# Making the transposed one-hot matrices on ScalarE, and holding the expanded tables as three bf16 parts

## The chip, the cores and the metric

The kernel runs on one core of one Trainium2 chip. The metric is the device time of one execution in microseconds (us); less is better. The core has five engines that run side by side and wait for each other through semaphores: TensorE (PE in the profile, with its weight loads as PEld), VectorE (DVE), ScalarE (ACT), GpSimd (POOL) and SyncE (SP). Transfers run on 16 DMA engines.

## The reference, cut to what matters

A graph of 3125 nodes with 256 features and 53125 edges goes through four layers, each with a normalisation ahead and a residual sum behind: a sum over neighbours, one with a weight block for each of 8 edge types, a transformer layer and a graph-attention layer. The last two are what the change touches. For each edge they form a score in each of 8 heads from a value of the edge's target and a value of its source, take the softmax over all edges of one target, and sum the sources' rows by it:

```python
# layer 2: a 256-wide query of the target against the key of the source
scores = jnp.einsum('ehd,ehd->eh', Q[dst], K[src]) * SCALE
...
out = jnp.zeros((n, H, D), msg.dtype).at[dst].add(msg)   # msg = V[src] * softmax weight
# layer 3: one number for each head of the target, one of the source
e = jax.nn.leaky_relu(s1[:, src] + s2[:, dst], ALPHA)
```

## The kernel before

Edges are sorted by target and cut into 464 tiles of 128 edges, one edge for each partition; a tile holds edges of one block of 128 targets. Four tiles are a group, so there are 116 groups, and eight groups are one pass of the hardware loop.

`attend` (L1095) does an attention layer, once as t2 (layer 2, 256 columns of query for each target) and once as t3 (layer 3, 8 numbers for each target). For each group it does this:

- **Gather.** GpSimd gathers the sources' rows from a table in memory, four indirect transfers for each group (L1202), into one of eight slots of `rows`. A slot is free when the sums of the group eight earlier are done.
- **Compare.** SyncE loads the group's target numbers, repeated on all partitions (`bl`, L1182). VectorE compares them with the partition's number (L1315) and so makes `oht`, a matrix of 128 targets by 512 edges with a one where the edge has that target.
- **Expand.** TensorE multiplies `oht` by the block's table (L1214), which puts each edge's query (t2) or target number (t3) into `pE`. All operands are fp32, and an fp32 product is two weight loads and two products in the records: eight of each for a group.
- **Score.** VectorE multiplies gathered keys by the expanded queries (L1393) and sums each head's 32 products (L1396); in t3 it only adds (L1399).
- **One-hot and weighting.** ScalarE makes the one-hot matrix `oh` for the sum in two passes, the absolute distance (L1298) and relu(1 - distance) (L1302). VectorE multiplies the gathered values by the softmax weights (L1425).
- **Sum.** TensorE multiplies `oh` by the weighted rows (L1241, two sums of two tiles), and VectorE adds the two sums into `acc` (L1416).

After every four groups comes a softmax step over 512 edges: a transpose (L1225), a copy on ScalarE (L1277), two scans on VectorE (L1367, L1370), a chain of small operations on one partition (L1328 to L1353), then exponentials on ScalarE, a transpose back (L1258) and a copy (L1289) into the weights `pcols`. Four groups with one such step are called a cycle here, and the groups of a cycle 0 to 3; the scan L1367 falls into group 0 and the copy L1289 into group 1.

Every engine runs its own list in the order in which `work(it, k)` writes it. VectorE's list for a group is: compare for the next group, softmax part, score of this group, add of the sums of the group six earlier, softmax chain, weighting of the group five earlier. TensorE's list is: transposes, sums, softmax products, expansion of the next group. ScalarE's is: softmax part, then `oh` for the group four earlier.

`layer2_in` (L795) makes the tables for t2: TensorE multiplies one block of nodes after the other by three weight matrices, ScalarE copies keys and values out, VectorE copies the query into `table` (L817). `layer3_in` (L827) does the same for t3, where ScalarE copies the 8 target numbers into `table` (L855).

Of the kernel before, what the change touches and what calls it, by code (L numbers as in the profile page):

```python
# [20 lines left out]
P = 128  # L21
# [56 lines left out]
def build(nc, x, src, dst, edge_type_8, edge_weight, L0_gnn_weight, L1_gnn_weight, L2_gnn_Wq, L2_gnn_Wk,  # L78
# [4 lines left out]
    def dram(name, shape):  # L83
        return nc.dram_tensor(name, shape, F32, kind="Internal").ap()
# [4 lines left out]
    ldst_seq = dram("ldst_seq", [ET * P])  # L89
# [7 lines left out]
    with top:  # L97
# [25 lines left out]
        table = sb(top, "table", [NP, NTP, D])  # L123
# [5 lines left out]
        weight = sb(top, "weight", [P, ET])  # L129
        rel_idx = sb(top, "rel_idx", [P, ET + 2 * LONG], I32)  # L130
# [5 lines left out]
        srcq = sb(top, "srcq", [P, ET])  # L136
        srcd = sb(top, "srcd", [P, ET])
        spare = sb(top, "spare", [P, G0])
        tri = sb(top, "tri", [P, P])
        rstd = sb(top, "rstd", [NP, NTP])  # L140
        nmr = sb(top, "nmr", [NP, NTP])

# [132 lines left out]
        def constants_and_edges(w0, s_w0, s_zero):  # L275

            with ExitStack() as c:
# [27 lines left out]
                seqt = sb(c, "seqt", [ET // 4, 3, 4, P])  # L305
                blank_block = sb(c, "blank_block", [1, P, 4])
# [88 lines left out]
                with nc.Block() as block:  # L395
# [11 lines left out]
                    def _(act):  # L407
                        act.wait_ge(s_sq, 1)
                        nc.scalar.activation(rstd[:, :], rstd[:, :], ACT.Sqrt).then_inc(s_sq, 1)
                        for k, seq in ((1, ldst_seq), (2, src_seq)):  # L410
                            act.wait_ge(s_trc, k + 1)
                            for i in range(4):
                                act.dma_start(seq[i * q * P:(i + 1) * q * P].rearrange("(p e) -> p e", e=P),
                                             seqt[:, k, i, :]).then_inc(s_seq, 16)
# [57 lines left out]
                    def _(dve):  # L472
# [83 lines left out]
                        for k in range(3):  # L556
                            dve.wait_ge(s_tr, k + 1)
                            v.tensor_copy(seqt[:, k, :, :], p_tr[0:q, :, :]).then_inc(s_trc, 1)
# [236 lines left out]
        def layer2_in():  # L795
            with ExitStack() as c:
                wt = sb(c, "w2", [P, 2, 3 * D])
# [10 lines left out]
                def put(who, eng, it, s, pO, made, taken, stored):  # L808
# [16 lines left out]
        def layer3_in():  # L825
            with ExitStack() as c:
# [20 lines left out]
                def put(who, eng, it, s, pO, made, taken, stored):  # L847
                    if who == "act":
# [6 lines left out]
                        nc.scalar.activation(table[:, bass.ds(it * 2 + s, 1), 0:H].rearrange("p t f -> p (t f)"),  # L855
# [239 lines left out]
        def attend(tag, table_of, front, floor=None, scale=1.0, slope=None):  # L1095
# [8 lines left out]
            with ExitStack() as c:  # L1104
                bl = sb(c, tag + "bl", [NP, 4, GA * P])
                oht = sb(c, tag + "oht", [NP, 2, GA * P])
# [3 lines left out]
                sc = sb(c, tag + "sc", [P, 2, H, LONG])  # L1110
                oh = sb(c, tag + "oh", [P, 4, GA, NP])
# [21 lines left out]
                 prob_made, probs_turned, pcols_made, factor_made, factors_spread, step, swept, raised, bent, turning, blank) = (  # L1133
# [3 lines left out]
                     "prob_made probs_turned pcols_made factor_made factors_spread step swept raised bent turning blank").split())  # L1137
# [37 lines left out]
                with nc.Block() as block:  # L1175
# [32 lines left out]
                    def _(pe):  # L1208
                        def expand(it, k):
# [52 lines left out]
                        pe.wait_ge(blank, 5)  # L1262
# [3 lines left out]
                    def _(act):  # L1266
                        def work(it, k):
                            c4, s = k % 4, k // 4 - 1
                            at = s % 2
                            if c4 == 0 and exists(it, k - 4):  # L1270
# [34 lines left out]
                        act.wait_ge(blank, 5)  # L1305
# [342 lines left out]
```

## Time and profile before

| | us |
|---|---|
| median of three timed runs | 3881.45 (3881.03 to 3882.03) |
| the profiled execution | 3892.17 |
| its span, first to last instruction | 3890.5 |
| t2, `attend` of layer 2 | about 1935 to 2770 of the span |
| t3, `attend` of layer 3 | about 3060 to 3865 of the span |

The profiled execution is the one whose instructions are shown. Over the whole span PE is busy 64%, PEld 46%, DVE 54%, ACT 27% and POOL 57%, but the stages have different limits, so a share over the span says little of one stage. A row of the trace names an engine, the line of the kernel, the operation, what it writes and reads (out<-in), how often, its time, and in brackets how long the engine had stood idle before it and what ended that.

### The profile page before, as it was taken

How to read it: one execution, taken by the hardware profiler on the slowest of the kernel's cores; microseconds unless marked ns; L12 is line 12 of the kernel's file. 1: busy time of each engine (PE TensorE's matmuls, PEld its weight loads, DVE VectorE, ACT ScalarE, POOL GpSimd, SP SyncE). 2: the span in 40 equal slices, each digit the busy share in tenths (PEclk: the TensorE clock that was granted, in tenths of full speed). 3: DMA queues.
4: the chain of work that ended last, by engine and by line, in shares of the span. 5: the costliest groups of instructions: out<-in, count | busy, mean ns of one | idle time of the engine just before them, and what ended most of it. 6: DMA issues, size and time to landing. Idle time of an engine off the chain costs nothing. (4 is left out here: it accounts for less than half of the span.)

```text
span 3890.5 us, 49305 instructions
## 1 busy us (share of the span) xinstructions
PE 2504.5 (64%) x8908; PEld 1801.8 (46%) x8909; DVE 2116.7 (54%) x4813; ACT 1042.6 (27%) x2703; POOL 2207.6 (57%) x1878
## 2 busy tenths in 40 slices
PE   1666666666437555554777777777654677777874
PEld 0444444444213333333455555555454456666663
DVE  5444444444253333344378888888645355555555
ACT  0422222222112000000323333333354333333332
POOL 1288888888701777775066666666000366666661
PEclk9966666666569777777878888888887677666666
DMA  6377777777665333334277777677100345544543
GB/s 209 60 101 104 101 102 102 102 103 100 89 208 218 104 104 105 104 105 88 79 225 205 203 202 203 195 206 190 30 0 6 117 131 137 138 132 128 133 129 62
DMA packets 268682, 492.02 MB, mean 126 GB/s; under 512 B 50195, under 2 KB 157293, under 8 KB 265310
## 3 DMA queue, kind: packets, MB, share of 16 engines
q0 software_dynamic: 149504, 310.86, 38.9%
q1 hardware_dynamic: 117534, 179.30, 14.9%
q10 hardware_dynamic: 1600, 1.40, 0.1%
q14 instruction: 33, 0.27, 0.0%
q8 instruction: 11, 0.18, 0.0%
HBM read 373.88 MB, written 117.50 MB: 126 GB/s over the span
## 5 line engine op out<-in xcount | busy, mean ns | idle before, releaser
L993 POOL DMA_INDIRECT partial<-msg,idx x464 | 753.7, 1624 | 238.1 <-ACT msg L975 110.5
L1202 POOL DMA_INDIRECT t3rows<-wh_table,t3idx x464 | 498.5, 1074 | 495.4 <-DVE t3idx L1428 245.4
L1202 POOL DMA_INDIRECT t2rows<-kv_table,t2idx x464 | 488.8, 1054 | 385.0 <-issue 168.8
L1046 POOL DMA_INDIRECT g1msg<-rel_table,g1idx x464 | 440.9, 950 | 323.0 <-DVE g1idx L1083 181.9
L1059 PE MATMUL g1pM<-g1msg,g1oh 128*128 128x256 f32 x928 | 332.8, 521 | 270.9 <-DMA g1msg<-rel_table,g1idx 225.8
L956 PE MATMUL pE<-table,join 128*128 x928 | 405.3, 607 | 107.5 <-ACT join L969 105.0
L1241 PE MATMUL t3pM<-t3rows,t3oh 128*128 128x264 f32 x928 | 381.3, 580 | 87.4 <-DVE t3rows L1425 86.0
L1059 PEld LDWEIGHTS g1pM<-g1msg,g1oh 128*128 128x128 f32 x928 | 228.9, 258 | 374.8 <-issue 206.4
L1241 PE MATMUL t2pM<-t2rows,t2oh 128*128 128x264 f32 x928 | 294.6, 472 | 110.0 <-DVE t2rows L1425 109.8
L956 PEld LDWEIGHTS pE<-table,join 128*128 128x128 f32 x928 | 233.0, 294 | 238.1 <-issue 217.5
L1241 PEld LDWEIGHTS t3pM<-t3rows,t3oh 128*128 128x128 f32 x928 | 252.6, 285 | 159.9 <-issue 76.2
L949 PE MATMUL pJ<-same,ohw 128*128 128x128 f32 x928 | 181.3, 355 | 190.1 <-DVE ohw L922 189.5
L1072 DVE TENSOR_TENSOR acc<-acc,g1pM 128x256 f32 x232 | 97.7, 421 | 363.3 <-PE g1pM L1059 345.8
L1241 PEld LDWEIGHTS t2pM<-t2rows,t2oh 128*128 128x128 f32 x928 | 201.6, 226 | 171.4 <-issue 110.9
L949 PEld LDWEIGHTS pJ<-same,ohw 128*128 128x128 f32 x928 | 153.5, 250 | 259.0 <-DVE ohw L922 256.6
L1214 PE MATMUL t2pE<-table,t2oht 128*128 x928 | 258.4, 429 | 18.9 <-DVE t2oht L1315 15.4
L933 DVE TENSOR_TENSOR idx<-where,spare 128x4 int32<-128x4 f32 x116 | 18.8, 162 | 446.2 <-DMA partial<-msg,idx 446.0
L975 ACT ACTIVATE msg<-pE 128x256 f32<-128x256 f32 x464 | 178.3, 384 | 309.9 <-PE pE L956 302.4
L1214 PEld LDWEIGHTS t2pE<-table,t2oht 128*128 128x128 f32 x928 | 202.1, 224 | 58.0 <-issue 24.4
L1416 DVE TENSOR_TENSOR acc<-acc,t3pM 128x264 f32 x232 | 99.5, 429 | 228.0 <-PE t3pM L1241 212.3
L617 ACT ACTIVATE rstd<-rstd 128x26 f32<-128x26 f32 x5 | 1.1, 225 | 757.1 <-DVE rstd L155 757.1
L1214 PEld LDWEIGHTS t3pE<-table,t3oht 128*128 128x128 f32 x928 | 166.3, 259 | 32.8 <-issue 23.2
(337 smaller groups left out, 4165.3 us busy)
## 6 DMA issues: line engine op xcount, KB each, us to landing
bs<-src_seq SPq DMA_DIRECT2D x116, 256.0 KB, 4.0
t2bl<-ldst_seq SPq DMA_DIRECT2D x116, 256.0 KB, 4.9
t3bl<-ldst_seq SPq DMA_DIRECT2D x116, 256.0 KB, 4.1
rel_table<-ry SPq DMA_DIRECT2D x26, 1024.0 KB
partial<-acc SPq DMA_DIRECT2D x4, 3328.0 KB, 23.3
part<-partial SPq DMA_DIRECT2D x4, 3200.0 KB, 25.0
partial<-msg,idx POOLq DMA_INDIRECT x464, 4.5
g1msg<-rel_table,g1idx POOLq DMA_INDIRECT x464, 2.8
```

Of the source, the lines that this page charges most:

```text
L933: v.tensor_tensor(idx[:, q % R0, :], where[:, :], spare[:, :], ALU.add).then_inc(idx_made, 1)
L949: ins = nc.tensor.matmul(pJ[q % 2][:, i * P:(i + 1) * P], ohw[:, q % 2, i, :], same[:, q % 2, i, :], start=True, stop=True)
L956: nc.tensor.matmul(pE[n % 2][:, 0:D], join[:, q % 2, i * P:(i + 1) * P], table[:, bass.ds(own[i], 1), :], start=True, stop=True).then_inc( ...
L975: nc.scalar.activation(msg[:, q % R0, i, :], pE[n % 2][:, 0:D], ACT.Copy).then_inc(messaged, 1)
L993: nc.gpsimd.indirect_dma_start(partial, bass.IndirectOffsetOnAxis(ap=idx[:, q % R0, i:i + 1], axis=0), msg[:, q % R0, i, :], None, compute ...
L1046: nc.gpsimd.indirect_dma_start(msg[:, q, i, :], None, rel_table, bass.IndirectOffsetOnAxis(ap=idx[:, q, i:i + 1], axis=0)).then_inc(filled ...
L1059: nc.tensor.matmul(product(q, i // 2), oh[:, q * G + i, :], msg[:, q, i, :], start=i % 2 == 0, stop=i % 2 == 1).then_inc(summed, 1)
L1072: v.tensor_tensor(at, at, product(q, pair).unsqueeze(1), ALU.add).then_inc(added, 1)
L1202: nc.gpsimd.indirect_dma_start(rows[:, k, i, :], None, table_of, bass.IndirectOffsetOnAxis(ap=idx[:, k, i:i + 1], axis=0)).then_inc(gather ...
L1214: ins = nc.tensor.matmul(pE[k % 2][:, i * front:(i + 1) * front], oht[:, k % 2, i * P:(i + 1) * P], table[:, bass.ds(own[i], 1), 0:front], ...
L1241: nc.tensor.matmul(product(g, i // 2), oh[:, g % 4, i, :], rows[:, g, i, front:wide], start=i % 2 == 0, stop=i % 2 == 1).then_inc(summed, 1)
L1416: v.tensor_tensor(a, a, product(k - LAG, pair).unsqueeze(1), ALU.add).then_inc(added, 1)
```

## The change

The compare goes from VectorE to ScalarE and becomes two passes: `away` is the absolute distance between the edge's target number and the partition's number, and `oht` is relu(1 - away). In ScalarE's list it stands first in a group, ahead of the softmax part. Both matrices and the loaded target numbers are bf16 now (small whole numbers, exact in it), so `bl` is half as many bytes.

The table that is expanded is held as three bf16 parts, high, middle and low, whose sum is the fp32 value; TensorE multiplies `oht` by each and adds the three in `pE`, so a tile has three bf16 products in place of one fp32 product. The parts are made by four VectorE operations: in `layer2_in` for each block of nodes as it comes, for t3 once at the start of `attend`. There TensorE and ScalarE wait for `ready`, which VectorE raises behind that. The remaining lines move tiles that only some layers need into shorter lifetimes, so that the parts have room.

```diff
...
+        def split(go, parts, of, rest, let_go=None):
+
+            v = nc.vector
+            hi, mid, lo = parts
+            go(v.tensor_copy(hi, of))
+            go(v.tensor_tensor(rest, of, hi, ALU.subtract))
+            if let_go is not None:
+                let_go()
+            go(v.tensor_copy(mid, rest))
+            go(v.tensor_tensor(lo, rest, mid, ALU.subtract))
...
-                        nc.vector.tensor_copy(table[:, bass.ds(it * 2 + s, 1), :].rearrange("p t f -> p (t f)"),
-                                              pO[s][0:NP, 2 * D:3 * D]).then_inc(taken[s], 1)
+                        n = [0]
+
+                        def go(ins):
+                            n[0] += 1
+                            ins.then_inc(s_split, 1)
+                            eng.wait_ge(s_split, it * 8 + (s * 4 + n[0]))
+                        split(go, [a[:, bass.ds(it * 2 + s, 1), :].rearrange("p t f -> p (t f)") for a in q_parts],
+                              pO[s][0:NP, 2 * D:3 * D], rest[:, :], lambda: eng.sem_inc(taken[s], 1))
...
-                        nc.scalar.activation(table[:, bass.ds(it * 2 + s, 1), 0:H].rearrange("p t f -> p (t f)"),
+                        nc.scalar.activation(s2[:, bass.ds(it * 2 + s, 1), :].rearrange("p t f -> p (t f)"),
...
-                bl = sb(c, tag + "bl", [NP, 4, GA * P])
-                oht = sb(c, tag + "oht", [NP, 2, GA * P])
+                bl = sb(c, tag + "bl", [NP, 4, GA * P], BF16)
+                oht = sb(c, tag + "oht", [NP, 2, GA * P], BF16)
+                rest = sb(c, tag + "rest", [NP, NTP, front]) if whole_of is not None else None
...
+                away = sb(c, tag + "away", [NP, GA * P], BF16)
...
-                                ins = nc.tensor.matmul(pE[k % 2][:, i * front:(i + 1) * front], oht[:, k % 2, i * P:(i + 1) * P],
-                                                       table[:, bass.ds(own[i], 1), 0:front], start=True, stop=True)
+                                for j, part in enumerate(parts):
+                                    ins = nc.tensor.matmul(pE[k % 2][:, i * front:(i + 1) * front], oht[:, k % 2, i * P:(i + 1) * P],
+                                                           part[:, bass.ds(own[i], 1), :], start=j == 0, stop=j == 2)
...
+                        def compare(it, k):
+                            act.wait_ge(bl_in[k % 4], it * 32 + (16 * (k // 4) + 16))
+                            need(act, oht_made, NA, it, k)
+                            nc.scalar.activation(away[:, :], bl[:, k % 4, :], ACT.Abs, scale=-1.0, bias=iota_p[:, :]
+                                                 ).then_inc(away_made, 1)
+                            act.wait_ge(away_made, it * NA + (k + 1))
+                            need(act, expanded, NA, it, k - 1)
+                            nc.scalar.activation(oht[:, k % 2, :], away[:, :], ACT.Relu, scale=-1.0, bias=ones[:, 0:1]
+                                                 ).then_inc(oht_made, 1)
...
+                            if exists(it, k + 1):
+                                compare(it, k + 1)
...
-                        def compare(it, k):
-                            dve.wait_ge(bl_in[k % 4], it * 32 + (16 * (k // 4) + 16))
-                            need(dve, expanded, NA, it, k - 1)
-                            v.tensor_scalar(oht[:, k % 2, :], bl[:, k % 4, :], iota_p[:, :], None, ALU.is_equal
-                                            ).then_inc(oht_made, 1)
...
-                            if exists(it, k + 1):
-                                compare(it, k + 1)
...
+                        if whole_of is not None:
+                            go = Link(dve, blank)
+                            go.n = 5
+                            split(go, [a[:, :, :] for a in parts], whole_of[:, :, :], rest[:, :, :])
+                        dve.sem_inc(ready, 1)
...
```

What this does to the order of the instructions is shown at three places. The first is VectorE's list in t2, from the score of a group 1 to that of a group 2, before and then after (`t2prod` and `t2sc` are the score, `t2rows` the weighted rows, `t2oht` the compare's matrix).

```order
L1396 TENSOR_REDUCE t2sc<-t2prod 128x4x8
L1425 TENSOR_TENSOR t2rows<-t2rows,t2pcols 128x4x264
L1315 TENSOR_SCALAR t2oht<-t2bl,iota_p 128x512
L1393 TENSOR_TENSOR t2prod<-t2rows,t2pE 128x1024
L1394 COPY t2idx<-src_idx 128x4
```

```order
L1430 TENSOR_REDUCE t2sc<-t2prod 128x4x8
L1459 TENSOR_TENSOR t2rows<-t2rows,t2pcols 128x4x264
L1427 TENSOR_TENSOR t2prod<-t2rows,t2pE 128x1024
L1428 COPY t2idx<-src_idx 128x4
L1430 TENSOR_REDUCE t2sc<-t2prod 128x4x8
```

The compare between the weighting and the next score is gone; nothing else of VectorE's list moved.

The second is ScalarE's list in t2 behind the copy of the softmax weights (`t2pcols`), from a group 1 to a group 2, before and then after (`t2dist` and `t2oh` are the two passes of the one-hot for the sum, `t2away` and `t2oht` those of the new compare).

```order
L1298 ACTIVATE t2dist<-iota_f,ldst 128x128
L1301 REGISTER_ALU
L1302 ACTIVATE t2oh<-t2dist,ones 128x512
L1298 ISA
L1298 ACTIVATE t2dist<-iota_f,ldst 128x128
```

```order
L1340 ACTIVATE t2dist<-iota_f,ldst 128x128
L1343 REGISTER_ALU
L1344 ACTIVATE t2oh<-t2dist,ones 128x512
L1300 ACTIVATE t2away<-t2bl,iota_p 128x512
L1302 REGISTER_ALU
L1304 ACTIVATE t2oht<-t2away,ones 128x512
L1340 ISA
L1340 ACTIVATE t2dist<-iota_f,ldst 128x128
```

Between the one-hot of one group and that of the next stand two passes over 512 columns that were not there.

The third is TensorE's list in t2, the expansion of two tiles, before and then after (`t2pE` takes the expanded queries; `query_hi`, `query_mid` and `query_lo` are the three parts).

```order
L1214 ISA
L1214 MATMUL t2pE<-table,t2oht 128x256
L1214 ISA
L1214 MATMUL t2pE<-table,t2oht 128x256
L1214 ISA
```

```order
L1244 MATMUL t2pE<-query_hi,t2oht 128x256
L1244 REGISTER_ALU
L1244 MATMUL t2pE<-query_mid,t2oht 128x256
L1244 REGISTER_ALU
L1244 MATMUL t2pE<-query_lo,t2oht 128x256
L1244 ISA
L1244 MATMUL t2pE<-query_hi,t2oht 128x256
L1244 REGISTER_ALU
L1244 MATMUL t2pE<-query_mid,t2oht 128x256
```

A tile has three products where it had one fp32 product (two in the records), and a register operation ahead of each, since each part has its own address.

## Rows read from the trace of the kernel before

**Rows 1.** Busy time by stretch: PE, PEld, DVE, ACT, POOL, then granted clock, DMA share, GB/s.

```profile
1935.00:2770.00 835.00, 596.31 (x2208) 453.20 (x2206) 688.09 (x1293) 277.69 (x794) 488.83 (x464) 0.84 0.68 193
3060.00:3865.00 805.00, 589.56 (x2230) 471.84 (x2228) 450.50 (x1208) 277.86 (x805) 498.53 (x464) 0.67 0.49 126
2313.00:2315.00 2.00, 2.00 (x11) 1.74 (x10) 1.81 (x5) 1.84 (x6) 1.59 (x2) 1.00 0.90 305
2337.00:2339.00 2.00, 2.00 (x6) 1.61 (x6) 1.45 (x2) 1.72 (x6) 1.39 (x3) 0.50 0.57 125
```

**Rows 2.** Waits in t2 (1984 to 2768): total, times, longest.

```profile
DVE t2prod L1393 <- DMA t2rows<-kv_table,t2idx: 19.0, 18, 2.6
DVE t2prod L1393 <- PE t2pE L1214: 15.2, 14, 1.4
```

**Rows 3.** Groups by line and shape: count, busy us, mean ns, idle before.

```profile
L1302 ACT ACTIVATE t2oh<-t2dist,ones 128x512 f32<-128x512 f32 x116 | 83.7, 722 | 3.8
L1315 DVE TENSOR_SCALAR t2oht<-t2bl,iota_p 128x512 f32<-128x512 f32 x116 | 55.4, 478 | 8.8 <-DMA t2bl<-ldst_seq 8.8
```

**Rows 4.** First and last of 26 scans in t2: start, length.

```profile
2023.78 0.42 DVE L1367 TENSOR_TENSOR_SCAN t2fwd<-t2marks,t2lev 128x128 f32<-128x128 f32 x1 [0.87 <-ACT t2lev L1277]
...
2707.11 0.41 DVE L1367 TENSOR_TENSOR_SCAN t2fwd<-t2marks,t2lev 128x128 f32<-128x128 f32 x1
```

**Rows 5.** Timeline of one cycle in t2, all engines.

```profile
2305.26 3.61 PE L1241 MATMUL t2pM<-t2rows,t2oh 128*128 128x264 f32 x8 [0.89 <-DVE t2rows L1425]
...
2310.18 1.27 ACT L1298 ACTIVATE t2dist<-iota_f,ldst 128x128 f32<-128x128 f32 x4
...
2310.93 1.46 POOL L1202 DMA_INDIRECT t2rows<-kv_table,t2idx  x1 [0.30 <-issue]
2311.49 0.48 DVE L1315 TENSOR_SCALAR t2oht<-t2bl,iota_p 128x512 f32<-128x512 f32 x1
...
2313.51 1.89 PE L1214 MATMUL t2pE<-table,t2oht 128*128 x8
...
2318.37 1.22 DVE L1393 TENSOR_TENSOR t2prod<-t2rows,t2pE 128x1024 f32<-128x1024 f32 x1 [0.93 <-DMA t2rows<-kv_table,t2idx]
...
2321.35 0.28 ACT L1277 ACTIVATE t2lev<-t2pB 128x128 f32<-128x128 f32 x1 [4.37 <-PE t2pB L1225]
...
2322.84 0.48 DVE L1315 TENSOR_SCALAR t2oht<-t2bl,iota_p 128x512 f32<-128x512 f32 x1
...
2323.23 0.42 DVE L1367 TENSOR_TENSOR_SCAN t2fwd<-t2marks,t2lev 128x128 f32<-128x128 f32 x1
```

**Rows 6.** The next cycle of t2.

```profile
2336.92 3.27 PE L1214 MATMUL t2pE<-table,t2oht 128*128 x8
...
2340.23 1.22 DVE L1393 TENSOR_TENSOR t2prod<-t2rows,t2pE 128x1024 f32<-128x1024 f32 x1 [1.02 <-PE t2pE L1214]
...
2351.64 0.45 DVE L1367 TENSOR_TENSOR_SCAN t2fwd<-t2marks,t2lev 128x128 f32<-128x128 f32 x1 [0.73 <-ACT t2lev L1277]
```

**Rows 7.** What writes `t2rows` from GpSimd: shortest, median and longest ns.

```profile
L1202 POOL DMA_INDIRECT t2rows<-kv_table,t2idx x464: 940/947/2002, 1941.6 to 2723.7; - x155
```

**Rows 8.** Timeline of t3, from a group 1 to a group 3.

```profile
3408.29 0.96 PE L1214 MATMUL t3pE<-table,t3oht 128*128 x8
...
3420.21 3.89 PE L1241 MATMUL t3pM<-t3rows,t3oh 128*128 128x264 f32 x8 [0.15 <-DVE t3rows L1425]
...
3424.33 0.43 DVE L1416 TENSOR_TENSOR acc<-acc,t3pM 128x264 f32 x1 [1.53 <-PE t3pM L1241]
...
3426.06 3.88 PE L1241 MATMUL t3pM<-t3rows,t3oh 128*128 128x264 f32 x8 [0.46 <-DVE t3rows L1425]
```

**Rows 9.** Waits in t3 (3100 to 3800): total, times, longest.

```profile
DVE acc L1416 <- PE t3pM L1241: 196.1, 176, 1.9
DVE t3sc L1399 <- DMA t3rows<-wh_table,t3idx: 26.8, 21, 2.9
```

**Rows 10.** Timeline of `layer2_in`, one block of nodes.

```profile
1905.41 0.42 DVE L711 COPY d2hT<-d2pT 128x256 f32<-128x256 f32 x1 [2.13 <-PE d2pT L669]
```

More of the change, by code:

```diff
@@ L81, in build, with dram @@
     top = ExitStack()
-    def dram(name, shape):
-        return nc.dram_tensor(name, shape, F32, kind="Internal").ap()
+    def dram(name, shape, dt=F32):
+        return nc.dram_tensor(name, shape, dt, kind="Internal").ap()
     edges = dram("edges", [EC + 1, P * 4])
     ordered = dram("ordered", [EC * P, 4])
-    ldst_seq = dram("ldst_seq", [ET * P])
+    ldst_seq = dram("ldst_seq", [ET * P], BF16)
     src_seq = dram("src_seq", [ET * P])
@@ L122, in build @@
         acc = sb(top, "acc", [NP, NTP, MW])
-        table = sb(top, "table", [NP, NTP, D])
         ident = sb(top, "ident", [P, P])
@@ L135, in build, with three_parts @@
         ldst = sb(top, "ldst", [P, ET])
[L136 to L139, printed above, removed]
         rstd = sb(top, "rstd", [NP, NTP])
         nmr = sb(top, "nmr", [NP, NTP])
+        early, queries, late = ExitStack(), ExitStack(), ExitStack()
+        table = sb(early, "table", [NP, NTP, D])
+        weight = sb(early, "weight", [P, ET])
+        rel_idx = sb(early, "rel_idx", [P, ET + 2 * LONG], I32)
+        srcq = sb(early, "srcq", [P, ET])
+        srcd = sb(early, "srcd", [P, ET])
+        spare = sb(early, "spare", [P, G0])
+        tri = sb(early, "tri", [P, P])
+        def three_parts(ctx, name, width):
+            return [sb(ctx, name + part, [NP, NTP, width], BF16) for part in ("_hi", "_mid", "_lo")]
+        def split(go, parts, of, rest, let_go=None):
[7 more added lines that the diff above has]
+            go(v.tensor_tensor(lo, rest, mid, ALU.subtract))
         def moments_on_vector(dve, of, st, s_st, s_sq, go):
@@ L305, in constants_and_edges @@
                 seqt = sb(c, "seqt", [ET // 4, 3, 4, P])
+                near = sb(c, "near", [ET // 4, 4, P], BF16)
                 blank_block = sb(c, "blank_block", [1, P, 4])
@@ L1093, in _, with attend @@
                             add(ITER - 1, q)
-        def attend(tag, table_of, front, floor=None, scale=1.0, slope=None):
+        def attend(tag, table_of, front, parts, whole_of=None, floor=None, scale=1.0, slope=None):
             dots = front == D
@@ L1136, in attend @@
                      "scores_turned level_made ends_made ends_turned into_made into_turned enter_made cuts_made gap_made "
-                     "prob_made probs_turned pcols_made factor_made factors_spread step swept raised bent turning blank").split())
+                     "prob_made probs_turned pcols_made factor_made factors_spread step swept raised bent turning blank ready away_made").split())
                 known = scored if dots else multiplied
@@ L1260, in work @@
                                 expand(it, k + 1)
-                        pe.wait_ge(blank, 5)
+                        pe.wait_ge(ready, 1)
                         steps(pe, work)
@@ L1303, in work @@
                                                      bias=ones[:, 0:1]).then_inc(oh_made, 1)
-                        act.wait_ge(blank, 5)
+                        act.wait_ge(ready, 1)
                         steps(act, work)
@@ L1615, in _ @@
                         sp.wait_ge(s_o, 16 * (len(cuts) + 1))
-        stages = [begin,
-                  add_by_source,
-                  collect,
-                  layer1_in, sum_relations,
-                  layer2_in, lambda: attend("t2", kv_table, D, floor=0.0, scale=SCALE), transformer_rest,
-                  layer3_in, lambda: attend("t3", wh_table, H, slope=0.2), last_layer_out]
-        for run in stages:
-            run()
+        with early:
+            for run in (begin, add_by_source, collect, layer1_in, sum_relations):
+                run()
+        with queries:
+            q_parts = three_parts(queries, "query", D)
+            layer2_in()
+            attend("t2", kv_table, D, q_parts, floor=0.0, scale=SCALE)
+        with late:
+            table = sb(late, "table_of_ffn", [NP, NTP, D])
+            transformer_rest()
+        with ExitStack() as final:
+            s2 = sb(final, "s2", [NP, NTP, H])
+            s2_parts = three_parts(final, "s2", H)
+            layer3_in()
+            attend("t3", wh_table, H, s2_parts, whole_of=s2, slope=0.2)
+            last_layer_out()
 _INS = ['x', 'src', 'dst', 'edge_type_8', 'edge_weight', 'L0_gnn_weight', 'L1_gnn_weight', 'L2_gnn_Wq', 'L2_gnn_Wk',
```

10 lines of the change are left out of this document (5 added, 5 removed).

## The prediction

> **What bounds the kernel now.** I read the busy time by stretch first, since only the two attention stages change in their loops [rows 1]. In t2 VectorE is busy 688 of 835 us, more than TensorE (596) and far more than ScalarE (278). In t3 it is busy 451 of 805 us, and TensorE, with 590, is the busier. So VectorE is near the bound in t2 and not in t3. The granted clock is 0.84 in t2 and 0.67 in t3: in t2 there are stretches at the full level (2.4 GHz) and at half of it, 1.2 GHz. Then the waits [rows 2]: in t2 VectorE's score waits 19.0 us for gathered rows and 15.2 us for the expansion, so even there it is not VectorE alone that sets the pace. Which of the two ends last has to be read place by place in the timeline.
>
> A cycle of four groups is the unit. From the first to the last of 26 scans are 25 cycles, (2707.11 - 2023.78) / 25 = 27.33 us each [rows 4]. I count 27 such cycles in t2. They mostly alternate between a long one, 2351.64 - 2323.23 = 28.41 us [rows 5, 6], and an ordinary one, which is then 2 x 27.33 - 28.41 = 26.25 us.
>
> **The ordinary cycle of t2.** The compare takes 0.48 us on VectorE, 116 times [rows 3]: 55 us, four in a cycle. Most of that is not on the path. The sums of a group 1 end at 2305.26 + 3.61 = 2308.87; they free the slot into which group 3's rows are gathered, and group 3's score starts at 2318.37 after 0.93 us of waiting for them [rows 5]. Three of the four compares, such as that at 2311.49, stand ahead of this wait. Without them VectorE only waits longer there. The fourth, at 2322.84, stands between the weighting and the scan at 2323.23, and the copy `t2lev` that the scan needs is done at 2321.63: the scan moves up by 0.39 us.
>
> The gathers themselves may get shorter. GpSimd's transfer at 2310.93 takes 1.46 us where the median is 0.947 [rows 5, 7], and the compare at 2311.49 runs inside it. It is one of the transfers that the score at 2318.37 waits for, and nothing between them is slack, so 0.51 us goes if the compare is the cause and nothing if it is chance. I take 0.51: the half-microsecond of stretch is what the compare lasts. A ScalarE pass of the same shape runs beside transfers too, so the new compare could in principle stretch them; the median says that this is not usual, with ScalarE busy a third of t2. Together the ordinary cycle loses 0.39 + 0.51 = 0.90 us.
>
> The Trainium skill (SBUF — State Buffer, "Who interferes with whom") says that a VectorE operation of the compare's kind can hold the port pair that it shares with GpSimd for its whole length, while ScalarE has ports of its own. The stretched transfer agrees. By that rule the 0.51 us goes in full; by the row alone it is anywhere from 0 to 0.51.
>
> **The long cycle of t2.** Here the granted clock is 0.50 in the stretch 2337 to 2339 [rows 1]. The expansion of group 2 takes 3.27 us, and the score waits 1.02 us for it [rows 6]; at the full clock the same eight products take 1.89 us [rows 5]. After the change they are twelve. No row has a bf16 product. The bounds, at the full clock: 0.12 us for each, as for t3's eight fp32 products of 8 columns (0.96 us) [rows 8], and 0.236, as for an fp32 product of 256 columns. I take half an fp32 product, 0.118, because the 8-column row is next to it: 12 x 0.118 = 1.42 us at the full clock and 12 x 3.27 / 16 = 2.45 us at half. The score then starts 0.82 us earlier. Behind it stand two more compares with no gather to wait for, 2 x 0.39 = 0.78 us. The scan at 2351.64 also waits 0.73 us for `t2lev`, whose transpose stands behind an expansion in TensorE's list; I count 0.3 of that. Sum: 1.9 us. With 0.236 for a product, the expansion takes 4.9 us, the score comes 1.6 us later, and the long cycle loses 0.6 us instead.
>
> So the mean cycle gains (0.90 + 1.9) / 2 = 1.4 us, and t2 gains 27 x 1.4 = 38 us.
>
> **ScalarE in t2.** It gets two passes a group, 2 x 0.722 = 1.44 us [rows 3], 167 us over t2, on top of 278. That is hidden as long as `t2lev` is not late. In its list three such pairs come between the copy of one softmax's weights and the next `t2lev`, 4.33 us, and it stood idle for 4.37 us ahead of `t2lev` [rows 5]. `t2lev` may also start some 0.65 us later than now: the scan is wanted at 2322.84 - 0.51 = 2322.33, and the copy takes 0.28. So there is 5.0 us of room for three pairs; above 1.67 us a pair, ScalarE decides. TensorE needs the matrix one group before VectorE needs the product, and ScalarE starts on it ahead of its own waits, so an expansion is not late by it. The bounds for a pass are 0.72 and 1.27 us, the latter being 512 columns in four passes [rows 5]; the new pass is one instruction of 512 columns, so I take 0.72.
>
> **t3.** One group's sums run 3.89 us from 3420.21. The add of their second half waits 1.53 us for them, the weighting follows, and the next sums start at 3426.06, which is 5.85 us on [rows 8]. The compare stands behind the weighting, and what is behind it on VectorE waits for TensorE, 196.1 us in all [rows 9]. So its 55 us are worth nothing here. The twelve products, shorter or not, stand between sums and sums where TensorE has 0.15 to 0.46 us to spare [rows 8]; at 0.12 us each they are 0.5 us longer at the full clock, and hidden by the weighting. What is left is the score's waits for gathered rows, 26.8 us in 21 places [rows 9]: with transfers shortened as in t2, 0.33 us each on the mean, 7 us.
>
> **What prepares the parts.** In `layer2_in` VectorE gets three more operations for each of 26 blocks, at 0.42 us some 1.3 us and with their waits 1.7; it is idle for 2.13 us a block there, waiting for TensorE [rows 10]. Uncovered it would be 26 x 1.7 = 44 us, but only what passes 2.13 counts, so nothing. In t3 four operations on 208 columns stand ahead of `ready`, once, at most 4 x 0.42 = 1.7 us, partly under the first loads: 1 us. Half the bytes in `bl` free DMA time that nobody waits for.
>
> **Sum.** The profiled execution is 3892.17 us: 3892.17 - 38 - 7 + 1 = 3848 us. The median of the timed runs is 10.7 us below the profiled execution, so 3837 us.
>
> **Rivals.**
>
> *The clock takes it back.* TensorE has less to do in t2 and waits as long for VectorE's softmax chain, so it may be granted half the clock more often. For it: t3, with little expansion, is granted 0.67, t2 0.84 [rows 1]. Against it: shorter groups bring the sums closer together. If all cycles are long ones that gain only the expansion and one compare, 28.41 - 0.82 - 0.39 = 27.2 us, t2 gains 4 us, and the time is 3892 - 4 - 6 - 11 = 3871 us. Products at 0.236 us come out near there as well: (0.6 - 0.9) / 2 x 27 is 4 us.
>
> *All of VectorE's time comes off.* If the gathers shorten by more than the path read here, each cycle gains four compares and a stretch, 4 x 0.48 + 0.51 = 2.4 us, 65 us in t2, and 15 in t3: 3892 - 80 - 11 = 3801 us. For it: VectorE's 688 of 835 us. Against: the waits of rows 2, which are there already.
>
> *ScalarE becomes the bound, and it is slower.* At 1.27 us a pass, three pairs are 7.6 us, 2.6 us more than the room of 5.0. Then `t2lev` and the scan are late in each cycle: 2.6 - 1.4 = 1.2 us over now, 32 us in t2, and t3, whose scan has TensorE's sums beside it, gains its 6: 3881 + 32 - 6 = 3907 us. It decides from 1.67 us a pair. Against it is the row of 0.722 us for a pass of the same width.
>
> The Trainium skill (ScalarE: Activation LUTs, "Rules for kernel authors") speaks for this rival: it wants simple elementwise work such as relu on VectorE, up to about three times faster there in bf16. The rows agree on the price (1.44 us against 0.48), but the rule weighs the operation and not which engine is waited for. By it the time would be that of this rival.
>
> **How the numbers follow.** The forecast, with 3815 to 3855 as its own range, has 0.62; the clock 0.15; all of VectorE's time 0.13; ScalarE 0.07; some other mishap 0.03. A measurement of this kernel can tell some 0.2% from no change, 7.8 us. The clock case lies just outside that bound and I split it, two thirds faster and one third within. That gives faster 0.85, the same 0.07, slower 0.08. The range leaves out part of the clock case's upper end and ScalarE's: 3800 to 3873.
>
> **What would show it.** Right: no compare on VectorE; cycles of t2 near 25.9 us; GpSimd's longest transfers in t2 mostly below 1.1 us; the score of group 3 still waiting for rows, longer than 0.93 us; t3's sums still some 5.85 us apart in plain groups; ScalarE idle for a short moment ahead of `t2lev`. Wrong: passes of `t2away` above 0.85 us, expansions of twelve products above 1.9 us at the full clock, t3's length changed by more than 15 us, or a granted clock in t2 well below 0.84.

## The result and the profile after

The changed kernel takes 3860.4 us (median of five, 3847.57 to 3874.74), the kernel before 3881.8 beside it: a ratio of 0.9942, interval 0.9918 to 0.9966. That is 22 us less, where 44 were forecast (3837). The 3860.4 us lie in the prediction's full range (3800 to 3873), but outside the 3815 to 3855 of its own mechanism, on the side of the clock rival's 3871. The profiled execution of the changed kernel is the slowest of its five, 3874.74 us with a span of 3872.9, so against the span before (3890.5) its trace has to account for 17.6 us.

Busy time by stretch, after, the same columns and stretches as [rows 1]:

```profile
1935.00:2770.00 835.00, 567.27 (x2700) 422.90 (x2699) 653.16 (x1194) 439.57 (x1053) 480.26 (x464) 0.80 0.63 177
3060.00:3865.00 805.00, 515.68 (x2656) 386.01 (x2656) 415.50 (x1079) 418.45 (x1014) 491.40 (x459) 0.65 0.42 107
```

The engines' work moved as the diff says. ScalarE rises from 278 to 440 us in t2, and VectorE and TensorE fall. But GpSimd is hardly quicker (489 before, 480 after), and the granted clock is lower in both stages, 0.80 for 0.84 and 0.65 for 0.67.

Scans after: the first, two that follow each other, and the last of 29 in t2, then the first and the last of 29 in t3:

```profile
1969.81 0.42 DVE L1401 TENSOR_TENSOR_SCAN t2fwd<-t2marks,t2lev 128x128 f32<-128x128 f32 x1 [0.74 <-ACT t2lev L1319]
...
2099.03 0.42 DVE L1401 TENSOR_TENSOR_SCAN t2fwd<-t2marks,t2lev 128x128 f32<-128x128 f32 x1
...
2124.15 0.42 DVE L1401 TENSOR_TENSOR_SCAN t2fwd<-t2marks,t2lev 128x128 f32<-128x128 f32 x1
...
2714.48 0.42 DVE L1401 TENSOR_TENSOR_SCAN t2fwd<-t2marks,t2lev 128x128 f32<-128x128 f32 x1
3076.29 0.42 DVE L1401 TENSOR_TENSOR_SCAN t3fwd<-t3marks,t3lev 128x128 f32<-128x128 f32 x1
...
3812.38 0.42 DVE L1401 TENSOR_TENSOR_SCAN t3fwd<-t3marks,t3lev 128x128 f32<-128x128 f32 x1
```

Twenty-eight cycles of t2 now take 744.7 us (26.60 each); before, from 1968.50 to 2733.39, they took 764.9 (27.32). In t3 they take 736.1 us, before (3095.86 to 3828.90) 733.0. So t2 gave 20.2 us, t3 cost 3.1, and all else gave 0.5: together the 17.6. This split is that of one execution each, and the changed kernel's is 14 us above its median. Apart from the first cycle of t2 (22.73 us), the shortest are 25.07 and 25.12 us, near the 26.25 - 0.90 = 25.35 forecast for the ordinary one. Most are 26 to 27.3, and at one place six in a row are within 0.1 us of this one's length (timeline of t2 after):

```profile
2256.83 0.42 DVE L1401 TENSOR_TENSOR_SCAN t2fwd<-t2marks,t2lev 128x128 f32<-128x128 f32 x1 [1.18 <-ACT t2lev L1319]
...
2263.81 0.34 PE L1261 MATMUL t2pB<-ident,t2into 1*128 1x1 f32 x2 [3.55 <-DVE t2ahead L1389]
2264.96 3.88 PE L1271 MATMUL t2pM<-t2rows,t2oh 128*128 128x264 f32 x8 [0.80 <-DVE t2rows L1459]
...
2271.04 1.26 DVE L1459 TENSOR_TENSOR t2rows<-t2rows,t2pcols 128x1056 f32<-128x1056 f32 x1 [1.54 <-ACT t2pcols L1331]
...
2273.22 1.22 DVE L1427 TENSOR_TENSOR t2prod<-t2rows,t2pE 128x1024 f32<-128x1024 f32 x1 [0.92 <-PE t2pE L1244]
...
2284.09 0.43 DVE L1401 TENSOR_TENSOR_SCAN t2fwd<-t2marks,t2lev 128x128 f32<-128x128 f32 x1 [1.21 <-ACT t2lev L1319]
```

It is 27.26 us long. TensorE stands still for 3.55 us during VectorE's softmax chain, and the sums behind it run 3.88 us; the granted clock there is 0.50 (2265 to 2268). The weighting, the score and the next scan are then each late by 0.9 to 1.5 us. Where the same eight products have the full clock they take some 2.0 us (2310.23). Of the groups' sums, 29 of 116 last over 3.3 us in t2 (26 before), and 84 of 116 in t3 (80 before): about as many as before.

Counted by cycle, t2 has more of the half clock. In 22 of its 28 cycles at least one of the four expansions runs at a granted clock below 0.75; before it was 15. A cycle with such an expansion takes 26.60 us on the mean (27.98 before), one without it 26.56 (26.55 before). So in these two executions the cycles without one gained nothing, those with one 1.4 us, and there are more of those.

In t3 the time that left VectorE came back as waiting for TensorE's sums. Between 3100 and 3800 that wait was 196.1 us before [rows 9] and is 246.2 after, 50 us more, where some 107 compares of 0.48 us (51 us) left:

```profile
DVE acc L1450 <- PE t3pM L1271: 246.2, 183, 2.3
```

The new passes and products have the forecast prices. ScalarE's passes, grouped by form:

```profile
L1304 ACT ACTIVATE t2oht<-t2away,ones 128x512 bf16<-128x512 bf16 x116 | 83.7, 722 | 6.0 <-PE t2pE L1244 1.3
...
L1300 ACT ACTIVATE t2away<-t2bl,iota_p 128x512 bf16<-128x512 bf16 x116 | 82.0, 707 | 13.7 <-DMA t2bl<-ldst_seq 13.3
```

At the full clock bf16 products of 256 columns start 0.11 us apart (2274.82, 2274.93), at half 0.21.

The stretched transfers did not go. Two that answer to the one in [rows 5], with the weighting (`L1459`) that each meets:

```profile
2263.59 1.24 DVE L1459 TENSOR_TENSOR t2rows<-t2rows,t2pcols 128x1056 f32<-128x1056 f32 x1
2264.32 1.34 POOL L1231 DMA_INDIRECT t2rows<-kv_table,t2idx  x1 [0.30 <-issue]
...
2317.34 1.24 DVE L1459 TENSOR_TENSOR t2rows<-t2rows,t2pcols 128x1056 f32<-128x1056 f32 x1
2317.54 1.86 POOL L1231 DMA_INDIRECT t2rows<-kv_table,t2idx  x1 [0.30 <-issue]
```

Each transfer ends 0.82 us behind the weighting's end, however early inside it it began: 2265.66 after 2264.83, 2319.40 after 2318.58. That holds within 0.02 us for all but two of the 139 long ones (over 1.1 us) that begin inside a weighting; most that begin in its last 0.13 us take their usual 0.95. Of t2's 464 transfers 64 last over 1.1 us (75 before), of t3's 76 (79 before). All 140 overlap a weighting; of the 151 that begin ahead of one, only one is stretched. The transfer of [rows 5] fits as well. Its weighting, in the trace before:

```profile
2310.31 1.26 DVE L1425 TENSOR_TENSOR t2rows<-t2rows,t2pcols 128x1056 f32<-128x1056 f32 x1 [0.52 <-ACT t2pcols L1289]
```

The transfer began 0.62 us into it and ended 0.82 us behind it. The compare at 2311.49, which began 0.56 us after the transfer, was there because on VectorE it followed the weighting.

### The profile page after: what moved, and what is told of

It is laid out like the page before. It is cut to its first block and busy times, and to the rows that moved or that the text cites. A ratio compares the mean times of both kernels' runs of the same rounds, so it can differ in the third digit from the quotient of the medians.

```text
span 3872.9 us, 53878 instructions
## 1 busy us (share of the span) xinstructions
PE 2408.4 (62%) x9836; PEld 1689.1 (44%) x9837; DVE 2055.6 (53%) x4663; ACT 1338.6 (35%) x3167; POOL 2195.6 (57%) x1878
## 5 line engine op out<-in xcount | busy, mean ns | idle before, releaser
L1231 POOL DMA_INDIRECT t2rows<-kv_table,t2idx x464 | 480.3, 1035 | 372.6 <-issue 168.9
L983 PE MATMUL pE<-table,join 128*128 x928 | 397.5, 595 | 108.4 <-ACT join L996 105.0
L996 ACT ACTIVATE join<-pJ 128x512 f32<-128x512 f32 x116 | 69.3, 597 | 329.0 <-PE pJ L976 329.0
L1427 DVE TENSOR_TENSOR t2prod<-t2rows,t2pE 128x1024 f32<-128x1024 f32 x116 | 140.9, 1215 | 60.5 <-DMA t2rows<-kv_table,t2idx 40.3
L1459 DVE TENSOR_TENSOR t3rows<-t3rows,t3pcols 128x1056 f32<-128x1056 f32 x116 | 145.0, 1250 | 38.5 <-ACT t3pcols L1331 24.0
```

Of the source, the lines that this page charges most:

```text
L983: nc.tensor.matmul(pE[n % 2][:, 0:D], join[:, q % 2, i * P:(i + 1) * P], table[:, bass.ds(own[i], 1), :], start=True, stop=True).then_inc( ...
L1231: nc.gpsimd.indirect_dma_start(rows[:, k, i, :], None, table_of, bass.IndirectOffsetOnAxis(ap=idx[:, k, i:i + 1], axis=0)).then_inc(gather ...
L1427: v.tensor_tensor(prod[:, :, :], rows[:, slot, :, 0:front], e, ALU.mult).then_inc(multiplied, 1)
L1459: v.tensor_tensor(m, m, pc.unsqueeze(3).to_broadcast([P, GA, H, HB]), ALU.mult).then_inc(weighted, 1)
```

## Experiments

Two theories stood against each other after the result. One: the half clock takes back what shorter work gives. The other: the clock takes back little, and the prediction overvalued the compare. The first pair does each half of the change alone; the rest holds the clock up, then takes the weighting out of the transfers' way.

**1. The compare alone.** Tables and one-hots stay fp32; ScalarE makes the matrix.

```diff
-for j, part in enumerate(parts): matmul(..., start=j == 0, stop=j == 2)
+matmul(..., whole, start=True, stop=True)      # fp32 table, fp32 oht
```

> One part alone: the compare is made by the two ScalarE passes, but the tables and the one-hot matrices stay fp32 and a tile is one fp32 product. Theory 'clock' (the time that VectorE gives up is lost because TensorE stands idle longer in t2 and is granted half the clock there more often): t2 cycles of 26.5 to 27.4 us as before, granted clock in t2 between 0.80 and 0.85, time 3865 to 3885 us. Theory 'VectorE' (the compare's leaving VectorE is what gained, and the products matter little): t2 cycles of 26.6 to 26.9 us, time 3855 to 3865 us. Both: ScalarE passes of fp32 of 0.72 us, t3 within 10 us of before.

**2. The bf16 parts alone.** The compare goes back to VectorE, as one bf16 instruction (0.35 us).

```diff
-activation(away, bl, Abs, ...); activation(oht, away, Relu, ...)   # ScalarE
+tensor_scalar(oht, bl, iota_p, is_equal)                           # VectorE
```

> The other part alone: bf16 one-hots, bf16 loads and three bf16 parts, with the compare on VectorE where it was. Theory 'clock': an expansion of 1.3 us instead of 1.9 leaves TensorE idle longer, the granted clock in t2 falls below 0.84, and the long cycles gain only what the shorter expansion gives: time 3870 to 3885 us. Theory 'VectorE': VectorE still has its compare (shorter in bf16, 0.25 to 0.48 us), so the time is 3875 to 3885 us. If instead the shorter products are what gained, 3855 to 3865 us.

Measured: the compare alone 3879.7 us, ratio 0.9986 (0.9975 to 0.9998), so 5 us. The bf16 parts alone 3864.4, ratio 0.9949 (0.9933 to 0.9965), 20 us. Their sum is the change's 22 within the intervals. The first time lies in the range that its expectation gave to the clock, the second in that of the shorter products. In both profiled executions 27 of t2's 28 cycles have an expansion at half the clock. In these executions t2 is, with the compare alone, 4.8 us shorter than before and t3 4.8; with the bf16 parts alone t2 is 5.0 shorter and t3 17.8, although the prediction had the products in t3 hidden. The bf16 half also shortens VectorE's compare, from 0.48 to 0.35 us; what that is worth was not separated.

Where the compare's time went is in VectorE's waits in t2 (1990 to 2680: total, times, longest), first before, then with the compare alone on ScalarE:

```profile
DVE t2rows L1425 <- ACT t2pcols L1289: 25.2, 25, 1.5
DVE t2prod L1393 <- PE t2pE L1214: 15.2, 14, 1.4
DVE t2prod L1393 <- DMA t2rows<-kv_table,t2idx: 14.3, 16, 1.7
```

```profile
DVE t2prod L1419 <- PE t2pE L1236: 43.8, 25, 1.8
DVE t2rows L1451 <- ACT t2pcols L1323: 37.6, 25, 1.5
DVE acc L1442 <- PE t2pM L1263: 13.8, 25, 0.6
DVE t2prod L1419 <- DMA t2rows<-kv_table,t2idx: 10.2, 11, 1.3
```

In that stretch some 25 x 4 x 0.48 = 48 us of compares left VectorE, and its waits for TensorE's expansion and for the softmax weights rose by 28.6 and 12.4 us.

**3. Idle products behind group 0.** The changed kernel, with 28 bf16 products whose result nobody reads, placed in TensorE's pause, in both attention layers.

```diff
     expand(it, k + 1)
+    if c4 == 0: 28 x matmul(pE[k % 2][:, 0:200], parts[0], parts[1])   # overwritten by the next expansion
```

> The changed kernel with 28 bf16 products of 200 columns added to TensorE's list behind the expansion in each group 0 of both attention layers, where TensorE waits for VectorE's softmax chain. They write the half of pE that was read already, and nothing reads them. Theory 'clock': TensorE is still at the full clock when the sums of group 1 start, these take 2.05 us instead of 3.6 to 3.9 in most cycles, and the t2 cycle falls to 24 to 25.5 us: 3800 to 3830 us, granted clock in t2 above 0.88. Rival 'gathers' (group 3's rows and the softmax chain set the cycle whatever the clock): the sums get shorter, but the cycle stays within 0.4 us of the changed kernel's 26.8: 3850 to 3870 us. Rival 'the added products are in the way': above 3880 us.

**4. Twelve more behind each other group.**

```diff
-    if c4 == 0: 28 x matmul(...)
+    (28 if c4 == 0 else 12) x matmul(...)
```

> As the run with 28 added products, and 12 more products of 200 columns behind the expansion in each group 1 to 3, where TensorE waits for the next weighting. Theory 'clock': the granted clock is near 1 in t2 and above 0.85 in t3, sums take 2.05 us throughout; t2 cycles of 24 to 25 us, t3 cycles of 22 to 24 us instead of 26.4: 3730 to 3790 us. Rival 'gathers': t2 stays above 26 us a cycle and t3 above 25: 3840 us or more. If the products are in the way while the clock is at half, t3 gets longer than 28 us a cycle: above 3900 us.

Measured: 3781.4 us, ratio 0.973 (0.9713 to 0.9747), and 3772.7, ratio 0.9712 (0.9693 to 0.973): 79 and 88 us less than the changed kernel, for work that computes nothing. The first is below the 3800 to 3830 expected, the second inside its 3730 to 3790. TensorE in t2 with the 28 products:

```profile
2413.95 2.57 PE L1243 MATMUL t2pE<-query_mid,query_hi 128*128 128x200 bf16 x28
2416.45 0.28 PE L1268 MATMUL t2pB<-ident,t2into 1*128 1x1 f32 x2
2417.23 2.04 PE L1278 MATMUL t2pM<-t2rows,t2oh 128*128 128x264 f32 x8 [0.51 <-DVE t2rows L1468]
```

Here the pause is filled, the granted clock is 1.00 (2417.3 to 2419.2), and the sums take 2.04 us where they took 3.88. Cycles of t2 fall to 25.6 us, of t3 to 24.2. With twelve more per group it is 26.1 and 23.3: more help in t3, a hindrance in t2, where 24 to 25 were expected.

**5. The same 28 on the kernel before**, and **6. on the bf16 parts alone**: what the change and its halves are worth with the clock held up.

```diff
+some = sb(tag + "some", [NP, P + 200], BF16)          # 5: a bf16 copy of a piece of the table
     expand(it, k + 1)
+    if c4 == 0: 28 x matmul(pE[k % 2][:, 0:200], some[:, 0:P], some[:, P:])   # 6: parts, as in 3
```

> The kernel before, with the same 28 idle bf16 products of 200 columns behind the first group of each turn in both attention layers as in the run with idle products added to the changed kernel (3781.4 us). Theory: the half clock hides part of what the change is worth, so that with the clock held up the change brings more than the 21 to 24 us it brings now; the prediction's working put it at 44. Then this kernel is at 3781 + 44 = 3825 us. Rival, simple addition: the idle products save 79 us here too, 3885 - 79 = 3806 us, and the change is worth 24 us as without them. Rival, the other way round: the change gained only by shortening products that ran at half clock; with the clock up both kernels wait for the same softmax and gathers, and this one is within 8 us of 3781 us.

> The bf16 tables and one-hots alone (the compare stays on VectorE as one bf16 instruction) with the same 28 idle products. It tells what moving the compare to ScalarE is worth with the clock held up; without idle products that part was worth 4 to 5 us. Theory: the compare lies on the path only in the cycles that VectorE leads, which a held clock makes more of: 0.39 us of it per cycle in some 56 cycles is 22 us, so 3803 us. Rival: it stays covered by the gathers' waits; within 6 us of 3781 us.

Measured: 3808.9 us, ratio 0.9798 (0.9784 to 0.9811), and 3788.9, ratio 0.9751 (0.9738 to 0.9764). Simple addition, 3806, was nearly right: the change is worth 3808.9 - 3781.4 = 27.5 us with the clock held up, 20.0 of it the bf16 parts and 7.5 the compare. The 7.5 is not clear of noise: the ratios' intervals of 3 and of 6 overlap from 0.9738 to 0.9747, and neither expectation of 6 held (3803 us, or within 6 us of 3781). Held up this far, the clock hides little of this change, and the 44 us are not there with it either. The bf16 parts' gain is in t2 this time (cycle 26.65, then 25.91) and not in t3 (24.02, then 23.96). What the compare does in t2 at the held clock is again seen in the wait for gathered rows (1990 to 2680), first with it on VectorE, then with it on ScalarE:

```profile
DVE t2prod L1432 <- DMA t2rows<-kv_table,t2idx: 20.4, 25, 2.4
```

```profile
DVE t2prod L1436 <- DMA t2rows<-kv_table,t2idx: 37.5, 28, 2.2
```

The cycle of t2 goes from 25.91 to 25.62 us: 0.29 of the 4 x 0.35 us. In the same two executions t3's goes the other way, from 23.96 to 24.23.

The half clock is not gone: of 116 groups' sums 19 are still over 3.3 us in t2 with the 28 products on the changed kernel (29 without), and 54 in t3 (84).

**7. The weighting reads one operand from PSUM, in layer 3 alone**, in the changed kernel. **9. The same edit in the kernel before**, compare on VectorE.

```diff
-pcols = sb(tag + "pcols", [P, 2, H, LONG])
+pcols = [pE[i][:, 512:512 + P] for i in range(2)]     # layer 3 only: its second bank is unused
```

> The changed kernel, with one edit in layer 3 alone: ScalarE puts the turned probabilities into the unused second bank of the two expansion buffers, so that VectorE's weighting there reads one operand from PSUM and one from SBUF; layer 2 keeps both in SBUF. Theory: the long GpSimd transfers (over 1.1 us against 0.94) are those that meet the weighting with two operands in SBUF. Then in layer 3 they go from 75 to under 10 and the mean transfer from 1.07 to under 0.97 us, and layer 2 keeps 60 to 75 long ones. Rival: any VectorE work on SBUF, or the DMA traffic, stretches them; both layers keep 60 to 75. Time: if layer 3's gathers are on the path, 5 to 10 us less than the changed kernel's 3860; if its clock-bound cycle sets the pace, no change.

> The kernel before, compare on VectorE and fp32 tables, with the one edit of the run that put layer 3's turned probabilities into PSUM. It asks directly whether the compare stretches GpSimd's transfers, as the prediction had it. Theory: it does not, the weighting with both operands in SBUF alone does; long transfers (over 1.1 us) in layer 3 go from 79 to under 10 with the compare still on VectorE, mean from 1.075 to under 0.97 us, and layer 2 keeps 60 to 80. Rival, the prediction's: the compare stretches some, so that layer 3 keeps 20 or more, and those lie over compares. Time: the same edit took 17 us off the changed kernel; here 10 to 17 us off 3885, by the rival under 8.

Measured: 7 takes 3843.7 us, ratio 0.9893 (0.9878 to 0.9908), 17 us below the changed kernel, where 5 to 10 were expected. The transfers into `t3rows` (count: shortest, median, longest ns), in the changed kernel and with the edit:

```profile
L1231 POOL DMA_INDIRECT t3rows<-wh_table,t3idx x464: 942/949/2102, 3053.1 to 3801.9; - x155
```

```profile
L1235 POOL DMA_INDIRECT t3rows<-wh_table,t3idx x464: 940/947/1193, 3040.2 to 3768.0; - x155
```

Those over 1.1 us fall from 76 to 4 in layer 3; in layer 2, without the edit, they are 71 (64 in the changed kernel). That settles what stretched them: the weighting with both operands in SBUF. With the compare still on VectorE (9) 25 long ones are left in layer 3, and 24 of these overlap a compare, such as this one:

```profile
3129.08 0.47 DVE L1319 TENSOR_SCALAR t3oht<-t3bl,iota_p 128x512 f32<-128x512 f32 x1
3129.21 1.16 POOL L1206 DMA_INDIRECT t3rows<-wh_table,t3idx  x1 [0.30 <-issue]
```

So the prediction's reading has a core: the fp32 compare does stretch a transfer that begins inside it, but only where the weighting does not come first. This one too ends 0.82 us behind VectorE's instruction (3130.37 after 3129.55), and as the compare is short, the 22 long ones that meet a compare alone are stretched by 0.21 to 0.26 us, not 0.51. Its time, 3881.4 us, ratio 0.9992 (0.998 to 1.0004), is no change, against 17 to 19 us for the same edit on the changed kernel. Why it pays there and not here is open. t3's cycles fell by 0.3 us here and by 0.8 there; its granted clock (3100 to 3800) fell here from 0.68 to 0.64 and rose there from 0.65 to 0.67, which may be part of it.

**8. Idle products by layer**: 28 behind group 0 in both, 12 behind the others in layer 3 alone. **10. That, with the edit of 7.**

```diff
-    (28 if c4 == 0 else 12) x matmul(...)
+    (28 if c4 == 0 else 0 if dots else 12) x matmul(...)   # dots: layer 2
+pcols = [pE[i][:, 512:512 + P] for i in range(2)]          # 10 only, layer 3
```

> The changed kernel with idle products placed by layer: layer 2 has 28 behind the first group of a turn (cycle of 25.6 us in that run against 26.1 with 12 more behind each other group), layer 3 has 28 and 12 (23.3 against 24.2). If the two layers' cycles are what they were in those two runs, 28 cycles times 0.47 us less than 3772.7: 3760 us. Rival: the difference of the cycles is a matter of the single profiled runs; 3770 to 3776 us.

> The best of both: the changed kernel with idle products placed by layer (3753.5 us) and layer 3's turned probabilities in PSUM. Theory: with the clock held, layer 3 waits 71 us for gathered rows in 48 places, and a gather of four transfers that meets the weighting is some 0.45 us shorter without it; 17 us or more come off: 3737 us or less. Rival: the two edits take the same waits, and TensorE's sums set the pace in layer 3; 3745 to 3754 us.

Measured: 3753.5 us, ratio 0.9674 (0.965 to 0.9698), and 3715.8, ratio 0.956 (0.9545 to 0.9575), the fastest version with the whole change, 170 us below the kernel before. In the last one t3 (3070 to 3640) has these busy times, in the columns of [rows 1]:

```profile
3070.00:3640.00 570.00, 507.11 (x4153) 417.41 (x4150) 366.01 (x987) 381.43 (x930) 406.35 (x427) 0.99 0.54 137
```

The granted clock is 0.99 and the cycle 21.6 us, for 26.3 in the changed kernel. The PSUM edit is worth 38 us there, more than the 17 expected.

**11. Both additions on the kernel before**, and **12. on the bf16 parts alone**.

```diff
-    if c4 == 0: 28 x matmul(...)                           # of 5 and of 6
+    (28 if c4 == 0 else 0 if dots else 12) x matmul(...)
+pcols = [pE[i][:, 512:512 + P] for i in range(2)]          # layer 3
```

> The kernel before with both additions of the fastest one (idle products by layer, layer 3's turned probabilities in PSUM), so that its distance to 3715.8 us is what the change is worth where neither the clock nor the weighting's transfers are in the way. Theory: still some 26 us, as with idle products alone, since the compare is hidden by TensorE's sums and by gathers: 3742 us. Rival: at the full clock VectorE's chain is what is left, and the compare in layer 3 is on the path too; 0.39 us in each of 56 cycles is 22 us, with 20 us for the bf16 products: 3758 us. Second rival, all four compares of a cycle and their stretch come off in both layers: 2.4 us in 56 cycles, 3850 us.

> The fastest kernel with the compare on VectorE (one bf16 instruction) in place of ScalarE's two passes. It splits that distance. Theory: the compare is worth 6 to 8 us, as with idle products alone (3788.9 against 3781.4): 3723 us. Rival: 22 us or more, 3738 us or above.

Measured: 3772.6 us, ratio 0.9718 (0.9705 to 0.9732), and 3715.3, ratio 0.957 (0.9549 to 0.9591). Neither expectation held: the bf16 parts, with the shorter compare that goes with them, are worth 57 us here, and the compare on ScalarE nothing that can be seen. By the cycles, 14 of the 57 are from t2 (26.38 to 25.88 us) and 41 from t3 (22.88 to 21.40). In t3 the clock is 0.95 with the fp32 tables and 0.99 with the bf16 parts, but only 13 and 6 of 116 groups' sums are over 3.3 us; seven more at some 1.9 us extra each are 13 of the 41 us at most. Where the other 28 come from was not separated.

## Why the prediction was right in sign and in its full range, and half wrong in size

- **The products: right in price, in part lucky in worth.** 0.118 us was taken for one at the full clock and 2.45 us for twelve at half; measured 0.11 and 12 x 0.21 = 2.5. This half of the change came to 20 us; its terms in the sum (0.82 + 0.3 us in every other cycle) were 15, all in t2. Alone it gave 5.0 us there and 17.8 in t3, with the idle products 20.6 and 1.8, so the place of the gain is not settled, and that 20 is near 15 shows little.
- **The compare ahead of the scan: right in kind, not settled in size.** Forecast 0.39 us a cycle of t2, and 0.29 measured at the held clock; but t3 lost 0.27 in the same executions, and in 12 and 10 t2's cycles are 25.88 and 25.82 us. That the other three compares of an ordinary cycle only lengthen VectorE's waits agrees with the rise from 20.4 to 37.5 us.
- **The step "0.51 us goes if the compare is the cause": wrong.** The stretch belongs to the weighting, which stayed. I saw a long transfer with a compare inside it and did not look at what else lay over it, nor at a second long transfer. At the prediction's own prices that voids 0.51 us in half of t2's cycles (7 us) and t3's 7 us: 14 of the missing 22. The 0.90 us forecast for the ordinary cycle did not show: t2's cycles without a half-clock expansion take 26.56 us, and took 26.55 before.
- **The step "two more compares with no gather to wait for, 0.78 us" in the long cycle: wrong.** With them gone the scan waits longer for `t2lev`: 0.73 us before [rows 6], 1.18 after. The long cycle went from 28.4 to 27.3 us, 1.1 and not 1.9. That is the price the clock rival gave it (27.2). The missing 0.8 us in half of t2's cycles are 11 us; with the 14 that is a little more than the 22, so the terms do not add up exactly.
- **The clock rival: half right.** The granted clock of t2 fell, as its case wanted, to 0.80, and cycles with an expansion at half the clock went from 15 to 22 of 28. But not all became such, and on the mean these take 26.60 us, not 27.2. Held up by the 28 idle products, the clock gave the change 27.5 us, not 44. It binds both kernels alike, by 77 to 79 us.
- **ScalarE: right.** 0.71 and 0.72 us a pass, 1.43 a pair against the 1.67 from which it would decide, and it is idle ahead of every `t2lev`, for 0.54 us at least (2.43 in the half-clock cycle). In t3 it has no idle time ahead of 14 of 29 `t3lev`, but no scan there waits for one. The preparation cost next to nothing, as forecast: t2's first scan is at 1969.81, before at 1968.50.
- **t3: wrong.** No gain in the profiled execution (a cycle of 26.29 us, before 26.18). That its compares are covered fits what was measured: the wait for sums rose by 50 us where 51 left. That its gathers would shorten fell with the stretch.

The Trainium skill (SBUF — State Buffer, "Who interferes with whom") says that a VectorE instruction with two SBUF inputs contends with a GpSimd instruction that reads SBUF, one with at most one such input, outside the two-port modes, does not, and that whoever issues first holds the shared pair to its end. The runs agree: 76 long transfers become 4 once the weighting's second operand is in PSUM, and of those that begin ahead of a weighting one in 151 is stretched. The same section infers that a `tensor_tensor` does not hold up the making of a transfer's descriptors; for these indirect transfers it did, up to 2.1 us for 0.95. The prediction took the compare's rule from that section and said that the stretched transfer agrees with it. It did not: the transfer began at 2310.93, ahead of the compare at 2311.49. The rule on two inputs named the instruction that lay there first.

## What to carry to other kernels

When a transfer or a pass is stretched, list everything that overlaps it in all such rows, and the ones that overlap without stretching it, before crediting the gain to the instruction you remove. Work taken off an engine that waits for others comes back as waits: add up the waits it would lengthen (here some 40 us for 48) before counting it. And where a stage's sums run at half the clock behind a pause of TensorE, products that compute nothing, put into the pause, can be worth more than a change of the arithmetic. And read a stage's gain from more than one pair of executions: the bf16 parts' 20 us lay in t3 in one pair and in t2 in the next.

## What the hardware showed that was not expected

- Idle products shorten a kernel: 28 a cycle, 2.57 us of work, took 77 us off the kernel before and 79 off the changed one.
- A GpSimd transfer that begins inside a `tensor_tensor` with both operands in SBUF, more than 0.13 us before its end, ends 0.82 us after it, however early it began; with one operand in PSUM it takes its 0.95 us. The 22 that an fp32 compare alone stretched in experiment 9 also ended 0.82 us after it.
- The bf16 parts are worth 20 us where layer 3's cycle is 24 to 26 us and 57 where it is 21 to 23: a part's value depends on what else is in the way.
- The five executions of the changed kernel span 27 us, with mean granted clocks of 0.737 to 0.753, the slowest at the lowest.
